# Spreads of B and C and the step-size products over all 128 rows of TensorE, in a four-layer state-space kernel

**Profile.** One profiled execution on the slowest core, in us unless ns is written; L12 is line 12 of the kernel. 1 busy time (PEld: TensorE's weight loads), 2 busy tenths in 40 slices (PEclk: granted clock), 3 DMA queues, 4 the chain that ended last, 5 costly groups with the idle time before them and its releaser, 6 DMA issues.

```text
span 698.7 us, 10129 instructions; the slowest of 8 cores (692.9 to 698.7 us)
## 1 busy us (share of the span) xinstructions
PE 634.9 (91%) x3540; PEld 454.8 (65%) x3540; DVE 563.9 (81%) x985; ACT 349.8 (50%) x1128; POOL 149.8 (21%) x97
## 2 busy tenths in 40 slices
PE   6999609999999999999999999999999999979980
PEld 4777607997732699794248997732799793327760
DVE  2879993489999847899988589999857899987880
ACT  3777211048896302789822048995302788923000
POOL 1000000023444002044410023444002144415000
PEclk9999957996988999888899997988999888889995
DMA  8999963881777498447866971776498359999997
GB/s 260 340 338 326 343 227 109 286 270 36 246 264 255 140 281 299 171 158 260 264 222 178 321 276 47 263 256 248 139 311 288 129 186 302 325 340 357 351 349 273
DMA packets 35843, 175.20 MB, mean 251 GB/s; under 512 B 3980, under 2 KB 4108, under 8 KB 35792
## 3 DMA queue, kind: packets, MB, share of 16 engines
q1 hardware_dynamic: 35792, 174.55, 74.7%
HBM read 155.66 MB, written 18.87 MB: 250 GB/s over the span
## 4 chain that ended last, share of the span: by engine, by line
PE 50%; DVE 18%; issue 6%; POOL 5%; ACT 4%; DVEq 0%
PE psum L885 12%; PE psum L926 11%; PE psum L911 7%; PE psum L1104 6%; DVE st L1631 5%; POOL weighed L1307 5%; PE psum L946 4%; ACT dA L1237 3%; DVE psum L1590 3%; PE psum L988 3%; DVE drive L1568 2%; PE psum L956 2%; PE psum L1053 1%; DVE early L1429 1%; DVE big L1705 1%
## 5 line engine op out<-in xcount | busy, mean ns | idle before, releaser
L946 PE MATMUL psum<-big,ys 128*72 128x512 f32 x360 | 181.2, 664 | 8.2 <-DVE ys L1602 8.2
L1237 ACT ACTIVATE dA<-steps,vec 128x64 f32<-128x64 f32 x720 | 178.3, 333 | 12.9 <-DVE steps L1543 7.1
L1307 POOL TENSOR_TENSOR weighed<-st,c_wide 128x1152 f32<-128x1152 f32 x44 | 116.4, 2646 | 200.1 <-DVE st L1631 181.1
L946 PEld LDWEIGHTS psum<-big,ys 128*72 128x72 f32 x360 | 55.1, 157 | 126.3 <-issue 103.7
L1631 DVE TENSOR_TENSOR_SCAN st<-dA,drive 128x1152 f32<-128x1152 f32 x48 | 122.6, 2555 | 5.4 <-issue 1.3
L885 PEld LDWEIGHTS psum<-early,big 128*128 128x128 f32 x768 | 86.4, 192 | 3.5 <-ACT weighed L1136 3.0
L885 PE MATMUL psum<-early,big 128*128 128x128 f32 x768 | 86.9, 276 | 0.5 <-DVE early L1403 0.5
L926 PE MATMUL psum<-hid,big 128*128 128x128 f32 x576 | 80.2, 305 | 0.0
L926 PEld LDWEIGHTS psum<-hid,big 128*128 128x128 f32 x576 | 76.9, 218 | 2.3 <-issue 1.8
L371 PE MATMUL sums<-big,con 128*128 128x288 f32 x256 | 63.9, 414 | 6.6 <-DMA con<-con_dram 6.6
L1590 DVE TENSOR_REDUCE psum<-weighed 128x72 f32<-128x1224 f32 x48 | 67.8, 1413 | 0.1
(11 more groups left out here) (206 smaller groups left out, 790.3 us busy)
## 6 DMA issues: line engine op xcount, KB each, us to landing
big<-outw_dram SPq DMA_DIRECT2D x64, 768.0 KB, 5.7
big<-inp_dram SPq DMA_DIRECT2D x48, 768.0 KB, 6.0
big<-x_dram SPq DMA_DIRECT2D x52, 576.0 KB, 19.0
big<-pe_dram SPq DMA_DIRECT2D x32, 768.0 KB, 6.0
out_dram<-big SPq DMA_DIRECT2D x20, 576.0 KB, 13.3
xpw<-xp_dram SPq DMA_DIRECT2D x4, 576.0 KB, 7.6
early<-x_dram SPq DMA_DIRECT2D x4, 576.0 KB, 11.1
out_dram<-early SPq DMA_DIRECT2D x4, 576.0 KB, 14.4
```

The lines of the kernel that those rows point to most:

```text
L946: ins = pe.matmul(acc[0:TOK, c, :], ys[:, m, :], w, start=(m == 0), stop=(m == end))
L1237: ins = act.activation(dA[:, n % 2, s, :].rearrange("p (b t) -> p b t", t=T)[:, :, 1:T], d, func, bias=bias, scale=neg_a[:, l, a:a + 1])
L1307: pool.tensor_tensor(products_of(m), st[:], c_wide[:], ALU.mult).then_inc(weighted, 1)
```

**Starting point.**

- three runs: 698.36, 699.28, 699.62 us
- the profiled execution: 700.45 us
- its span, slowest core (0): 698.7 us
- spans of all cores: 692.9 to 698.7 us
- mean granted TensorE clock, core 0: 0.901 of full speed
- busy: TensorE, VectorE, ScalarE, GpSimd: 634.9, 563.9, 349.8, 149.8 us
- step-size matmuls (L988): 96 of 49 rows, 0.395 us median
- spreads of B (L997), of C (L1002): 24 and 24 of 32 rows, 0.587 us median each
- diagonals on VectorE (L1636): 8 of 32x576, 0.746 us median

**Reference program.**

```python
tok = pooled(x) @ pe_w + pe_b                    # 2048 -> 768
xs, z = split(layernorm(tok) @ in_w)             # 768 -> 2 x 1536
xc  = silu(conv3(xs) + conv_b)
dbc = xc @ xproj_w                               # 1536 -> 48 + 16 + 16
d_r, Bp, Cp = dbc[..., :48], dbc[..., 48:64], dbc[..., 64:]
delta = softplus(d_r @ dtproj_w + dtproj_b)      # 48 -> 1536
for t in range(9):                               # states: 1536 x 16
    s = exp(delta[t] * A) * s + delta[t] * Bp[t] * xc[t]
    y[t] = sum_n(s * Cp[t])
out = resize(((y + xc * D) * silu(z)) @ out_w)   # 1536 -> 2048
```

**Patch.** The left operand, the right operand and the diagonal products now span all 128 rows. The added rows of the step weights are cleared once at the start by GpSimd, ahead of the first load of these weights; rows 96 to 127 of `dbc` are cleared too. The constants that pick B or C and hold the diagonal are zero in the other rows already.

```diff
-    dtw = dt_all[0:RANK + 1]
+    dtw = dt_all
-    diag = weighed[R_BC:DBC, 1].rearrange("p t n -> p (t n)")[:, 0:STATE * TOK]
+    diag = weighed[:, 1].rearrange("p t n -> p (t n)")[:, 0:STATE * TOK]
...
-                sp.dma_start(dtw[:], dt_d[l]).then_inc(dtw_full, 16)
+                sp.dma_start(dtw[0:RANK + 1], dt_d[l]).then_inc(dtw_full, 16)
+            sp.wait_ge(dtw_cleared, 1)
             small(0)
...
-            pick = [con[R_BC:DBC, C_PICK + k * P:C_PICK + (k + 1) * P] for k in range(2)]
+            pick = [con[:, C_PICK + k * P:C_PICK + (k + 1) * P] for k in range(2)]
...
-                    ins = pe.matmul(dst[:, (m - lo) * TP:(m - lo + 1) * TP], dtw[:, m * P:(m + 1) * P], dbc[0:RANK + 1, :],
+                    ins = pe.matmul(dst[:, (m - lo) * TP:(m - lo + 1) * TP], dtw[:, m * P:(m + 1) * P], dbc[:, :],
                                     start=True, stop=True)
...
+            pool.memset(dt_all[:], 0.0).then_inc(dtw_cleared, 1)
+            pool.wait_ge(dtw_cleared, 1)
+            o.link(pool.memset(dbc[DBC:P, 0:TOK], 0.0))
...
-                                  dbc[R_BC:DBC, 0:TOK].unsqueeze(1).broadcast_to([2 * STATE, hi - lo, TOK]),
-                                  con[R_BC:DBC, C_DIAG + lo:C_DIAG + hi].unsqueeze(2).broadcast_to([2 * STATE, hi - lo, TOK]),
+                                  dbc[:, 0:TOK].unsqueeze(1).broadcast_to([P, hi - lo, TOK]),
+                                  con[:, C_DIAG + lo:C_DIAG + hi].unsqueeze(2).broadcast_to([P, hi - lo, TOK]),
                                   ALU.mult).then_inc(diag_ready, 1)
```

More of the change, by code:

```diff
@@ L646, in products_of @@
         return weighed[:, m % 2, :, 0:STATE].rearrange("p t n -> p n t")
-    xpw_full, dtw_full = sem("xpw_full"), sem("dtw_full")
+    xpw_full, dtw_full, dtw_cleared = sem("xpw_full"), sem("dtw_full"), sem("dtw_cleared")
     skipped = sem("skipped")
```

**After the run.** The edit hardly moved the run time (+0.49%).

The kernel after takes 702.59 us (median of 4 runs, 702.21 to 703.24) against 699.34 us (4 runs, 698.36 to 699.62) for the kernel before: a ratio of 1.0049, 95% interval 1.0037 to 1.0061, so it is slower by 3.3 us. The profiled execution took 702.55 us. Its slowest core (4) spans 700.8 us, and the median core 699.55 us where it was 694.7 us before. On two later occasions the same kernel took 722 and 725 us, with the clock of all cores at 0.81 through long stretches. The explanation rests on the first comparison and on kernels without that, and the ratios, not the medians, leave out single executions in which one die ran longer than the other at a lower clock.

The account below looks back on a forecast made before the run. VectorE was taken to pace the recurrence, and the DMA engines to bound the last layer and after. Sum: 699.3 - 1.2 (layers 0 to 2) - 3.3 (layer 3) = 694.8 us, range 690.5 to 700.0.

Parts of the forecast that it names:

- full rows hold the clock: Opening of each recurrence: clock follows the array's filled part; 8 to 10 us at half clock become 4 to 5 us earlier gates.
- The pause of 0.7 us for ScalarE's copies of C: Opening of each recurrence: if this pause still drops the clock, nothing changes (699 us); same was given 0.22.
- the touched operations keep their durations: Step-size matmuls (0.71 us) and spreads of B (2.17 us) stay within 0.1 us; VectorE's diagonals stay too; clears off the path.
- The step that failed: Layer 3: earlier gates release weight buffers earlier, DMA leaves its standstill earlier; 3.3 of some 4.5 us reach the end.
- The second step that failed: Layers 0 to 2: VectorE hides most of the earlier gates; 0.4 us gained in each, 1.2 us.
- The reading of 0.85: Matmuls on 72 columns: clock 0.85 with TensorE busy 10.00 of 10.00 us, taken as following the array's filled part.
- The rival named: Late recurrence: TensorE waits for VectorE, clock falls at three turns, 2.5 us each less the gain, about 702 us; slower 0.12.

**Why the prediction was wrong.**

The main cause: full rows hold TensorE's clock at 1.00 through the gates, so these end some 5 us sooner; but the output products behind them may not begin before VectorE's second z gate, which stands at a fixed place of its recurrence. TensorE waited 19.4 us for it, 4.9 us in each of four layers. Behind this wait its clock is 0.50, and the first four output products take 3.41 us where five took 2.31 us before. The three layers ahead of the turns, the points where one layer hands over to the next, came out 2.4 us longer in sum. In the last layer the first load of x is issued 2.2 us later, with DMA at 0.35 of its capacity from 570 to 580 us where it had 0.79, and the end of the kernel is DMA alone. The kernel went from 699.34 to 702.59 us, where 694.8 us had been forecast.

- **That full rows hold the clock was right.** From 294 to 296 and from 300 to 304 us of layer 1 it reads 1.00 after, and 0.50 and 0.58 before. With full rows in the spreads of B and C alone it was held in layer 0 as well, from 160 to 172 us. The pause of 0.7 us for ScalarE's copies of C, which had been named as a reason why nothing might change, stayed and did not lower the clock.
- **That the touched operations keep their durations was right.** The first four step-size matmuls take 0.71 us before and after, and the six spreads of B 2.17 us. VectorE's diagonals took 0.75 us at the median, as before. The Trainium skill, "TensorE: Matmul & The Clock Gate", section "Why this matters for your kernels", says that a matmul over 32 rows takes the time of one over 128; the trace agrees with 2.17 us for both. The clears cost nothing that can be told from the scatter: `dbc` of layer 0 moved by 0.4 us in the median, while it lies between 154.8 and 157.1 us over the cores of the two kernels. And the changed kernel with TensorE's wait filled, clears and wide operands included, took 700.4 us beside 702.95 us for the kernel before.
- **The step that failed: of the 4 to 5 us by which the gates end sooner in the last layer, 3.3 us reach the end, because buffers are released earlier.** The gain stopped at the next block: the output products began 0.3 us sooner, not 5. Buffers of gate weights were released earlier, but the last loads of x stand in the queue behind a load that needs a buffer of output weights, and that one waits for TensorE and so for VectorE: SyncE waited 9.9 us there, after 2.2 us before (core 1). After a gain up to 570 us, DMA had moved 0.52 MB less by 590 us. With the first nine loads of x issued ahead of that load, TensorE unchanged, the kernel took 699.4 us beside 702.95 us for the kernel before; the kernel before was not run with its loads moved, so this shows that DMA sets the end, and not the size of the loss.
- **The second step that failed: VectorE hides most in layers 0 to 2, and 1.2 us are gained.** They became 2.4 us longer. VectorE paces the recurrence, but not its end: the products started at 0.50 and, as before the change, went on at 0.81 from about 325 us. So TensorE, which had still waited 6.9 to 9.7 us in sum for VectorE's gated products in the kernel before, had 0 to 4.5 us of such waits after, and reached the turn later. With TensorE's wait filled by matmuls over 128 rows the three layers were 1.1 to 1.5 us shorter each, and the kernel took 700.4 and 699.5 us on two occasions, beside 702.95 and 700.55 us for the kernel before. How much of the 2.4 us is the slow start and how much the 0.81 is open: with the wait filled by matmuls over 32 rows, two cores both started layer 1 at 0.50, and the one at 1.00 ahead of the turn reached it after 78.5 us, the one at 0.81 after 80.4 us.
- **The reading of 0.85 as an array that is filled only in part was wrong.** The same output products on 72 columns, in a kernel whose wait was filled over 128 rows, ran at 1.00 with TensorE busy 10.00 of 10.00 us (core 1, 320 to 330 us).
- **The rival named was close in time (702 us) and half right in cause.** It was that TensorE waits for VectorE late in the recurrence, and that the clock falls at the turn. TensorE does wait for VectorE and lose its clock, but right behind the gates; the stretch behind the turn kept its 50.7 us. That the number came close is luck. Slower was given a chance of 0.12, although the trace of before already held the two rows that speak for it: in layer 1 of core 1 the z gate ended at 315.86 us and the gates at 316.42 us, so there was room for less than 1 us of gain.

What stays open: the shares of the layers ahead of the turns and of the DMA end were read from times between marks. The changed kernel was run twice more, at 722 and 725 us with a long spell at 0.81, so its 3.3 us were not measured beside the kernels with a filled wait. What was measured in the same rounds is that matmuls over 128 and over 32 rows in TensorE's wait, which differ in nothing but the rows, came out 0.37% apart, the 128 rows faster.

**What to carry to other kernels.**

Before you speed up one engine's block, look in the trace at what the next block on this engine waits for; if it is another engine's step that ends within a microsecond, the gain becomes a wait. On TensorE such a wait cost twice here: behind 4.9 us of wait the clock was 0.50, and four matmuls took 3.41 us where five had taken 2.31 us. And in a queue that is served in order, count which load waits for which buffer: transfers with no such need belong ahead of it.

**What the runs showed of the hardware.**

In these kernels filled rows decided over the clock where busy time did not. With five matmuls over 32 rows in TensorE's wait it was busy 10.00 of 10.00 us and granted 0.73 from 310 to 320 us on core 1; with five equal ones over 128 rows it was busy 9.42 us and granted 1.00.

A third value of the clock, 0.81, came up in the output products of nearly all kernels. On core 1 it came after a spell at 0.50 and the return from it, both before and after the change. But no such spell is needed: on one of the two occasions with the wait filled over 128 rows, cores 4 to 7 stood at 0.81 from 327 to 333 us after 0.99 or 1.00 from 306 to 327 us, while cores 0 to 3 read 1.00. Core 5:

```profile
327.00:333.00 6.00, 6.00 (x12) 1.82 (x11) 5.96 (x7) 2.71 (x12) 2.64 (x1) 0.81 0.82 269
```

```profile
395.00:405.00 10.00, 10.00 (x91) 10.00 (x90) 6.81 (x28) 2.33 (x7) 4.83 (x8) 1.00 0.80 275
```

That row is of the kernel after, core 1. The 0.81 can also last: on two occasions the kernel after took 722.33 and 725.0 us with 0.81 held over the turn and the long blocks of matmuls, and each of its eight executions took more than 721 us. In the same rounds the kernel before took 699.36 and 700.55 us, though 5 of its 13 executions beside the second took 713 to 716 us, and the kernel with filled waits took 699.5 us. What brings the long spell on stays open; no run isolates it. The danger is larger than the 3.3 us that the change first cost.
